# Layer 0 of a graph network: the edge kernel applied once per node, then selected per edge

## The diff under test

Preparation now applies kernel and bias to every node: `edge_table` holds 17 rows of 32 for a node (16 bond features and the bias), 3200 x 17 rows, made by TensorE, copied by ScalarE and stored to memory. An edge's message is then the sum over 17 rows of its node, weighted by its bond features and 1. In the message stage, 250 edges (a piece) share a run of 384 rows of that table, three chunks of 128. TensorE spreads the 17 weights over 384 rows, VectorE compares and multiplies in one operation per chunk (three of 1,000 columns per super), and TensorE contracts. SP reads four table starts into registers per super in place of two, and issues four table loads in place of two window loads; bonds, index and their high parts come a super ahead. Where a piece spans more than 22 nodes, the old general path is taken. `make_pairs` and the general path move into their own function.

```diff
+PIECE = 2 * EDGE_TILE
+PIECES = SUPER // PIECE
+CLOSE_CHUNKS = 3
+CLOSE_ROWS = CLOSE_CHUNKS * 128
...
-    window_table = nc.dram_tensor("window_table", (TABLE_TILES * NODE_TILE, SPLIT * 128), F32, kind="Internal").ap()
+    edge_table = nc.dram_tensor("edge_table", (NODES * ROW, D), F32, kind="Internal").ap()
...
             def _(sp):
                 sp.dma_start(rows_i[:, 0, :], by_prep(dst_rows)).then_inc(rows_loaded, 16)
+                sp.wait_ge(cols_cleared, 1)
+                for g in range(EDGE_PS):
+                    sp.dma_start(x_cols_sb[g * D:(g + 1) * D, 0:N], x_cols).then_inc(kernel_loaded, 16)
+                    sp.dma_start(node_kernel_sb[g * D:(g + 1) * D, :], node_kernel).then_inc(kernel_loaded, 16)
                 sp.dma_start(rows_i[:, 1, :], by_prep(src_rows)).then_inc(rows_loaded, 16)
                 sp.dma_start(starts[:, :], span_starts.partition_broadcast(PREP)).then_inc(rows_loaded, 16)
-
+                sp.dma_start(col_i[:, 0, :], src_cols).then_inc(cols_loaded, 16)
+                sp.dma_start(col_i[:, 1, :], dst_cols).then_inc(cols_loaded, 16)
+
+                sp.wait_ge(tiles_known, 1)
+                for to, of in ((low_dram, low), (first_dram, first_i), (spread_dram, spread), (piece_first_dram, piece_first_i), (piece_spread_dram, piece_spread)):
+                    sp.dma_start(to.rearrange("o (q c) -> (o q) c", q=PREP), of[:, :]).then_inc(prep_stored, 16)
+                sp.wait_ge(prep_stored, 80)
+                sp.dma_start(low_wide[:, :], low_dram.partition_broadcast(EDGE_TILE)).then_inc(near_loaded, 16)
+                for to, of in ((first, first_dram), (spread_row, spread_dram), (piece_first, piece_first_dram), (piece_spread_row, piece_spread_dram)):
+                    sp.dma_start(to[:, :], of).then_inc(near_loaded, 16)
                 sp.wait_ge(cleared, 1)
                 sp.dma_start(node_feats[:, 0:FULL, :], x[0:FULL * NODE_TILE, :].rearrange("(h p) d -> p h d", p=NODE_TILE)).then_inc(nodes_loaded, 16)
                 sp.dma_start(node_feats[0:TAIL, FULL, :], x[FULL * NODE_TILE:N, :]).then_inc(nodes_loaded, 16)
-                sp.dma_start(col_i[:, 0, :], src_cols).then_inc(cols_loaded, 16)
-                sp.dma_start(col_i[:, 1, :], dst_cols).then_inc(cols_loaded, 16)
-                for to, of in consts[:len(consts) // 2]:
+                for to, of in consts:
                     sp.dma_start(to, of).then_inc(consts_loaded, 16)
-                sp.wait_ge(wide_ready, 1)
-                sp.dma_start(window_table.rearrange("(h p) c -> p h c", p=NODE_TILE),
-                             x_wide[:, :, :, :, :].rearrange("p h s r d -> p h (s r d)").bitcast(F32)).then_inc(wide_stored, 16)
-                for to, of in consts[len(consts) // 2:]:
-                    sp.dma_start(to, of).then_inc(consts_loaded, 16)
-                sp.wait_ge(wide_stored, 16)
+                sp.wait_ge(rows_ready, 1)
+                sp.dma_start(by_prep(row_table[ROWS_DST, :]), pick_16[:, 0, :]).then_inc(rows_stored, 16)
+                sp.dma_start(by_prep(row_table[ROWS_DST_NEAR, :]), near_16[:, :]).then_inc(rows_stored, 16)
+                sp.dma_start(by_prep(row_table[ROWS_SRC, :]), pick_16[:, 1, :]).then_inc(rows_stored, 16)
+                sp.wait_ge(halves_ready, 2)
+                for side in range(2):
+                    for half in range(HALVES):
+                        sp.dma_start(by_prep(half_table[side, half, :]), halves[:, side, half, :]).then_inc(rows_stored, 16)
+                sp.wait_ge(rows_stored, 16 * (3 + 2 * HALVES))
+                sp.wait_ge(nodes_loaded, 32)
...
+            @block.tensor
+            def _(pe):
+                pe.wait_ge(kernel_loaded, 32 * EDGE_PS)
+                for h in range(NODE_TILES):
+                    rows = slice(h % EDGE_PS * D, (h % EDGE_PS + 1) * D)
+                    if h >= EDGE_PS:
+                        pe.wait_ge(edge_copied, h - EDGE_PS + 1)
+                    for part in range(2):
+                        here = slice(part * ROW * D // 2, (part + 1) * ROW * D // 2)
+                        last = nc.tensor.matmul(edge_ps[:, h % EDGE_PS, part, 0:ROW * D // 2], x_cols_sb[rows, h * NODE_TILE:(h + 1) * NODE_TILE],
+                                                node_kernel_sb[rows, here], start=True, stop=True)
+                    last.then_inc(edge_made, 1)
...
+                for h in range(NODE_TILES):
+                    act.wait_ge(edge_made, h + 1)
+                    nc.scalar.activation(edge_rows[:, h, :].rearrange("p (a r) -> p a r", a=2), edge_ps[:, h % EDGE_PS, :, 0:ROW * D // 2],
+                                         ACT.Copy).then_inc(edge_copied, 1)
+                    if (h + 1) % STORE_TILES == 0:
+                        tiles = slice(h + 1 - STORE_TILES, h + 1)
+                        act.wait_ge(edge_copied, h + 1)
+                        act.dma_start(edge_table.rearrange("(h p r) d -> p h (r d)", p=NODE_TILE, r=ROW)[:, tiles, :], edge_rows[:, tiles, :]).then_inc(edge_stored, 16)
...
+                step(v.tensor_reduce(piece_widest[:, :], piece_spread_row[:, :], AX.X, ALU.max))
+                step(v.tensor_scalar(is_close[:, :], piece_widest[:, :], float(CLOSE_NODES - 1), None, ALU.is_le))
...
+        def store_bonds(sp, s, slot, start):
+
+            sp.wait_ge(bond_split, s - 1)
+            sp.sem_inc(slot_free, 1)
+            at = BONDS_AT[0]
+            sp.dma_start(bond_parts_dram[:, bass.ds(start, SUPER)], bond[at:at + SPLIT * BOND, slot, :].bitcast(F32)).then_inc(bond_stored[slot], 16)
+
+        def load_bonds(sp, slot, start):
+
+            for at in BONDS_AT[:SPLIT]:
+                sp.dma_start(bond_whole[at:at + BOND, slot, :], bond_rows[:, bass.ds(start, SUPER)]).then_inc(bond_loaded[slot], 16)
+
+        def bond_low(slot):
+
+            low = bond[64:128, slot, :]
+            nc.gpsimd.tensor_tensor(low, bond_whole[64:128, slot, :], low, ALU.subtract).then_inc(bond_split, 1)
...
+        TABLE_SLOTS = 4
+        table_rows = sb(ctx, name("table_rows"), [128, TABLE_SLOTS, PIECES, CLOSE_CHUNKS, D], F32)
+        product = sb(ctx, name("product"), [128, 2, CLOSE_CHUNKS, SUPER], F32)
...
+        def fourfold_loop(engine, body):
+
+            for slot in range(TABLE_SLOTS):
+                body(slot, slot)
+            with engine.Fori(1, SUPERS // TABLE_SLOTS - 1) as r:
+                for slot in range(TABLE_SLOTS):
+                    body(r * TABLE_SLOTS + slot, slot)
+            for slot in range(TABLE_SLOTS):
+                body(SUPERS - TABLE_SLOTS + slot, slot)
...
+        def sync_close(sp):
+            def edges(s, slot):
+                start = s * SUPER if isinstance(s, int) else sp.snap(s * SUPER)
+                before = start - 2 * SUPER if isinstance(s, int) else sp.snap(s * SUPER - 2 * SUPER)
+                if not early(s, 2):
+                    store_bonds(sp, s, slot, before)
+                load_bonds(sp, slot, start)
+                if not early(s, 2):
+                    sp.wait_ge(product_done, s * CLOSE_CHUNKS - CLOSE_CHUNKS)
+                    sp.sem_inc(slot_free, 1)
+                sp.dma_start(index[:, slot, :], row_table[ROWS_DST_NEAR:ROWS_DST_NEAR + 1, bass.ds(start, SUPER)].partition_broadcast(128)).then_inc(index_loaded[slot], 16)
+
+            def rows(s, slot):
+                first_rows = [sp.value_load(piece_first[0:1, bass.ds(s * PIECES + w, 1)], min_val=0, max_val=(N - 1) * ROW) for w in range(PIECES)]
+                if not early(s, TABLE_SLOTS):
+                    sp.wait_ge(turned_done, s * CLOSE_CHUNKS - (TABLE_SLOTS - 1) * CLOSE_CHUNKS)
+                    sp.sem_inc(slot_free, 1)
+                for w in range(PIECES):
+                    sp.dma_start(table_rows[:, slot, w, :, :], edge_table[bass.ds(first_rows[w], CLOSE_ROWS), :].rearrange("(p c) d -> p c d", c=CLOSE_CHUNKS)
+                                 ).then_inc(table_loaded[slot], 16)
+
+            def body(s, slot):
+                rows(s, slot)
+                if another(s):
+                    edges(s + 1, (slot + 1) % 2)
+
+            sp.wait_ge(bond_cleared, 2)
+            edges(0, 0)
+            fourfold_loop(sp, body)
+            store_last_bonds(sp)
+
+        def vector_close(dve):
+            def body(s, slot):
+                dve.wait_ge(index_loaded[slot], times(s, slot) * 16)
+                for c in range(CLOSE_CHUNKS):
+                    dve.wait_ge(spread_done, s * CLOSE_CHUNKS + c + 1)
+                    by_group = lambda a: a.rearrange("p (k e) -> p k e", e=GROUP)
+                    nc.vector.scalar_tensor_tensor(out=by_group(product[:, slot, c, :]), in0=by_group(index[:, slot, :]), scalar=close_node[:, c:c + 1],
+                                                   in1=spread_ps[:, SUPER_GROUPS * c:SUPER_GROUPS * (c + 1), 0:GROUP],
+                                                   op0=ALU.is_equal, op1=ALU.mult).then_inc(product_done, 1)
+
```

(194 more changed lines are left out.)

234 lines of the change are left out of this document (129 added, 105 removed).

## The computation

```python
edge_index_t = jnp.stack([src, dst], axis=1)
# layer 0, with atom_features = x, bond_features = edge_attr_16 (100000 x 16)
edge_mats = (bond_features @ kernel + bias).reshape(e, d, d)          # d = 32
neighbors = atom_features[pair_indices[:, 1]]                         # x[dst]
transformed = jnp.einsum('eij,ej->ei', edge_mats, neighbors)
segment_sum(transformed, pair_indices[:, 0], num_segments=n_atoms)    # by src
```

## Baseline

| | before |
|---|---|
| median of 3 runs | 2067.26 us (2065.42 to 2069.34) |
| the profiled execution | 2067.22 us, span 2065.4 us |
| VectorE busy | 1688.8 us (82%) |
| TensorE matmul busy | 1874.1 us (91%) |
| TensorE weight loads busy | 1397.8 us (68%) |
| ScalarE busy | 1296.9 us (63%) |
| GpSimd busy | 768.8 us (37%) |
| granted TensorE clock, 120 to 600 us | 1.00 of full |
| busy in 120 to 600 us: TensorE, VectorE | 472.5 us, 436.6 us |

### Profiler output for the unedited kernel

How to read it: one execution, slowest core, us unless ns; L and a number is a source line. 1 busy time by engine, 2 the same in 40 slices (tenths; PEclk the granted TensorE clock), 3 DMA queues, 4 the chain that set the end, 5 groups by cost and what they waited for, 6 DMA issues and landing times. The chain is left out here.

```text
span 2065.4 us, 45175 instructions
## 1 busy us (share of the span) xinstructions
PE 1874.1 (91%) x12850; PEld 1397.8 (68%) x12851; DVE 1688.8 (82%) x1936; ACT 1296.9 (63%) x1885; POOL 768.8 (37%) x517
## 2 busy tenths in 40 slices
PE   0899999999998999999999995999999999999774
PEld 0455555555555999999999994666666666666674
DVE  4799999999998999999999984777777777677695
ACT  1444444444445999999999982666666666666662
POOL 0334444433331000000000004888888888888100
PEclk9999999999998999999999996999999999999655
DMA  5333333333331000000000003444444443444000
GB/s 157 112 108 112 112 112 110 112 112 107 111 109 31 1 0 0 0 0 0 0 0 0 0 0 73 95 93 94 95 95 95 94 94 91 95 95 95 3 0 9
DMA packets 116964, 135.34 MB, mean 66 GB/s; under 512 B 43663, under 2 KB 101527, under 8 KB 116934
## 3 DMA queue, kind: packets, MB, share of 16 engines
q1 hardware_dynamic: 96400, 123.40, 21.7%
q0 software_dynamic: 19200, 10.07, 3.5%
q10 hardware_dynamic: 1334, 1.51, 0.2%
HBM read 115.82 MB, written 18.63 MB: 65 GB/s over the span
## 5 line engine op out<-in xcount | busy, mean ns | idle before, releaser
L883 PE MATMUL src_sums_ps<-src_place,src_masked 125*128 125x400 f32 x3200 | 582.6, 344 | 5.7 <-DVE src_place L844 5.7
L883 PEld LDWEIGHTS src_sums_ps<-src_place,src_masked 125*128 125x128 f32 x3200 | 582.2, 189 | 6.5 <-DVE src_masked L837 6.4
L1150 DVE TENSOR_SCALAR pick_m<-index_m,node_id 128x1000 fp32r<-128x1000 int16 x550 | 424.9, 824 | 186.5 <-PE gather_ps_m L1283 174.5
L1129 POOL DMA_INDIRECT node_rows_m<-hidden_table,src_id_m x400 | 527.0, 1317 | 121.8 <-issue 116.3
L501 DVE TENSOR_TENSOR outer_m<-bond_ps_m,x_sb_m 128x1000 f32<-128x1000 f32 x400 | 470.3, 1197 | 55.6 <-PE turned_ps_m L600 46.2
L1283 PE MATMUL gather_ps_m<-pick_m,pair_parts 128*128 128x500 f32 x1300 | 392.2, 418 | 9.6 <-DVE pick_m L1150 9.6
L687 POOL TENSOR_TENSOR bond_m<-bond_whole_m,bond_m 64x1000 fp32r<-64x1000 f32 x100 | 233.2, 2332 | 350.1 <-ACT bond_m L548 350.1
L805 ACT ACTIVATE src_place<-node_iota,src_quarter_col 125x800 fp32r<-125x800 int16 x300 | 287.8, 960 | 54.3 <-PE src_sums_ps L883 54.1
L844 DVE TENSOR_SCALAR src_place<-node_iota,src_quarter_col 125x800 fp32r<-125x800 int16 x500 | 298.9, 631 | 10.6 <-PE src_sums_ps L883 3.3
L1283 PEld LDWEIGHTS gather_ps_m<-pick_m,pair_parts 128*128 128x128 f32 x1300 | 225.5, 192 | 97.1 <-issue 42.0
L644 PE MATMUL bond_ps_m<-bond_m,spread_bond_sb 128*128 128x500 f32 x800 | 274.4, 425 | 2.6 <-POOL bond_m L687 2.4
(11 more groups left out here) (136 smaller groups left out, 1714.9 us busy)
## 6 DMA issues: line engine op xcount, KB each, us to landing
index_m<-row_table SPq DMA_DIRECT2D x150, 250.0 KB, 3.3
gathered_m<-window_table SPq DMA_DIRECT2D x200, 64.0 KB, 1.8
bond_whole_m<-bond_rows SPq DMA_DIRECT2D x200, 62.5 KB, 2.4
bond_parts_dram<-bond_m SPq DMA_DIRECT2D x100, 125.0 KB, 3.0
bond_m<-bond_parts_dram SPq DMA_DIRECT2D x100, 125.0 KB
bond_m<-bond_parts_dram SPq DMA_DIRECT2D x200, 62.5 KB
mask_m<-half_table SPq DMA_DIRECT2D x100, 125.0 KB, 2.8
node_rows_m<-hidden_table,src_id_m POOLq DMA_INDIRECT x400
```

Of the source, the lines that this page charges most:

```text
L883: last = nc.tensor.matmul(sums_ps[:, a, b, 0:HALF_QUARTER], masked[:, slot, t, 2 * a:2 * a + 2, :].rearrange("p q c -> p (q c)"), place[:, ...
L1129: pool.indirect_dma_start(node_rows[:, slot, t, :], None, hidden_table, bass.IndirectOffsetOnAxis(src_id[:, at:at + 1], 0)).then_inc(rows_ ...
L1150: nc.vector.tensor_scalar(pick[:, pick_slot(h), :], index[:, slot, :], node_id[:, h:h + 1], None, ALU.is_equal).then_inc(pick_ready, 1)
```

## Expected

The prediction took SP's issuing to bound the message stage at about 6.6 us per super: 2067 + 84 for the stage + 20 for preparation = 2171, say 2170 us, 8 times in 10 between 2070 and 2240 us.

## Measured

New time over old: 1.0789, so slower.

The changed kernel takes 2229.54 us (median of four runs, 2228.43 to 2234.17) against 2068.3 us for the kernel before in the same comparison: 1.0789 times as long, with a 95% interval of 1.0772 to 1.0806. The profiled execution took 2229.53 us, its span is 2227.6 us.

What follows compares the result with a forecast made beforehand.

Steps and rivals of the forecast that it cites:

- the sync engine's queue became the limit of the message stage: Message stage: SP's issuing was to bound it at about 6.6 us per super instead of 5.76, 84 us longer.
- VectorE needs 3 x 1.20 = 3.6 us.: Message stage, per super: three operations left on VectorE, each costing what a product did, 1.20 us.
- The gap between the window loads and the next index is register work, mainly reads.: SP's queue before, 303.09 to 305.02 us: no semaphore wait, mainly reading two window starts.
- I put one read at about 0.5 us.: SP's queue: price of one start read into a register; two added reads about 1 us per super.
- the 0.2 us taken off for the longer unrolling: SP's work per super: 6.8 us, less a little for the loop unrolled four times, so about 6.6 us.
- Even if reads overlap and cost 0.1 us each, SP needs 6.0 us.: Message stage: claimed SP time per super with cheap, overlapping reads, against 5.76 us before.
- Preparation 20 us longer.: Before the message stage: making and storing the node table, with SP issuing nearly all transfers serially, adds 20 us.
- The other side, 4.0 us per super by TensorE and VectorE.: Message stage if SP's reads and issues cost far less: 1911 us total; chance of faster by over 0.2%, 0.22.
- the round through ScalarE, GpSimd, TensorE and VectorE: Rival from the experiments: a super's bonds pass four engines before buffers come free, holding 7.3 us; no chance given.
- TensorE's clock: Rival from the experiments: TensorE, granted 0.79 in the message stage against 1.00 before, is itself the limit; no chance given.
- The bytes of the table loads: Rival from the one-load experiment: these bytes hold the message stage, so 2230 us with one load too; no chance given.

## Afterwards

### Why the prediction was right, and which term it sized too small

The forecast was slower, 2170 us with a range of 2070 to 2240 us; measured were 2229.5 us, against 2068.3 us before: the forecast direction and cause, but about 60 us above the forecast and near the upper end of its range. The main cause is the one forecast: the sync engine's queue became the limit of the message stage, which is 139 of the 162 us longer span. It has to read four table starts from memory into registers and issue eight transfers per super, and that takes 7.31 us, where a super (1,000 edges) took 5.81 us before. Two numbers show it: the queue's list of waits, which held 0.85 us per super before, is empty after; and with just two more reads and two more loads put into the kernel before, that kernel took 2221 us.

- *"VectorE needs 3 x 1.20 = 3.6 us."* Right: the three operations take 1.26 us each, 3.8 us per super. The gain is real and is spent waiting: VectorE idled 364 us before them, because TensorE, GpSimd and ScalarE in turn waited for the bond loads of the sync engine.
- *The gap between the window loads and the next index is register work, mainly reads.* Right: with the starts computed instead of read (the same number of bytes, but not the edges' own rows), the gap before the table loads fell from 3.10 to 0.44 us, a super from 7.31 to 4.95 us, and the kernel to 2003.9 us.
- *"I put one read at about 0.5 us."* This is the term that was too small. It came from one unrolled super, whose gap of 1.2 us for two reads would have allowed 0.6. In the loop one read with its check is 2.66 / 4 = 0.67 us. The two added reads cost 1.34 us instead of 1.0, the two added loads 1.0 instead of 0.9, and the 0.2 us taken off for the longer unrolling weren't there: with two reads left on the queue, the gap was 1.79 us in the longer loop and 1.76 us before. So the queue's work is 7.31 us where the forecast said 6.6, and the stage grew by 139 us instead of 84.
- *"Even if reads overlap and cost 0.1 us each, SP needs 6.0 us."* This floor was wrong. It kept the full price of the two old reads. With the four values read by one multiple load without bounds checks, all four cost 0.42 us together, the gap is 0.86 us, a super takes 5.25 us, and the kernel 2033 us, less than before the change.
- *Preparation 20 us longer.* About right: the stage's first load is issued at 74.77 us instead of 50.69, 24 us later.
- *The other side, 4.0 us per super by TensorE and VectorE.* No run came near it. Without any reads the queue's own work was still about 4.7 of 4.95 us, so what the new arithmetic could reach under a lighter queue stays open.

Two rivals fell. If the round through ScalarE, GpSimd, TensorE and VectorE had held the period, the run without reads would have stayed at 2230 us, and giving ScalarE half of the reads and loads would have cost time; it gave 2061 us, 0.9957 times the kernel before (interval 0.9939 to 0.9974). If TensorE's clock had held it, the kernel before with two more reads and loads on its queue, at a granted clock of 1.00, wouldn't have been as slow, and the queue of the changed kernel would have shown waits for the engines. The bytes of the table loads don't hold it either: one issue that writes as many bytes in place of four gave 2099.7 us.

The Trainium skill says in "DMA: Bandwidth & Descriptors", under "Issuing engines are not separate DMA queues", that issuing from several engines saves only the sequencer's time to initiate a transfer, usually small against the transfer itself. What is saved is as it says, and one issue is small against its transfer here too (0.47 us, against 1.8 us from issue to landing). The sum per super isn't small against the period: four issues take 1.90 us, and moving two of them with their reads, which the sentence doesn't speak of, was worth 168 us.

### What to carry to other kernels

Count what one queue must do per step, its register reads and address arithmetic included, and set that sum beside the period before making the engines' work cheaper: here the sync engine was at 4.97 of 5.81 us already, and the page didn't count it as busy. When a step's number of separately addressed transfers doubles, price each with its read: 0.67 + 0.47 us here. The remedies that the runs showed are to share them between two queues, or to read the addresses together and unchecked where the bounds are certain by construction.

### What the runs showed of the hardware

A read of one value from on-chip memory into a register, with a check of its bounds, costs 0.67 us on the sync engine. Reads don't overlap: two on the queue made a gap of 1.79 us and four one of 3.10 us, against 0.44 us with none. By the trace's rows the load is 0.27 us of that; a load of four values takes 0.30 us, and read so, without checks, four cost 0.42 us together.

A queue can be the limit without looking full. Of the 7.12 us of one super of the changed kernel only 3.40 us are rows of transfers in the sync engine's timeline. The Trainium skill says in "Perfetto Trace Analysis", under "What "DMA-bound" means", that a kernel bound by its DMA sequencer shows a track that is solid DMA slices; this timeline differs, since the register work between the slices isn't drawn in it. The sign here was that the gaps had the same few lengths over the whole stage, and that the list of the queue's waits was empty.

TensorE's granted clock was 1.00 in the message stage before and 0.79 in the changed one, of which this is the row from 130 to 760 us (columns: the stretch, its us, busy us of TensorE, its weight loads, VectorE, ScalarE, GpSimd, the granted clock, DMA share, GB/s):

```profile
130.00:760.00 630.00, 441.81 (x2760) 186.56 (x2755) 323.03 (x259) 141.32 (x258) 198.43 (x86) 0.79 0.40 97
```

In the changed kernel TensorE stood idle for two microseconds and more 40 times between 130 and 760 us, and part of its matmuls after that ran at the lower of its two levels, 1.2 GHz: a pair of spreading matmuls took 1.20 us at one point (granted clock 0.50 from 408.80 to 410.10 us) and 0.72 us at another (1.00 from 410.80 to 411.60 us), as in these rows of its timeline:

```profile
408.86 1.20 PE L826 MATMUL spread_ps_m<-bond_m,spread_close_sb 128*128 128x500 f32 x2
...
410.87 0.72 PE L826 MATMUL spread_ps_m<-bond_m,spread_close_sb 128*128 128x500 f32 x2
```

This followed from the waiting and wasn't its cause: with the reads taken out the granted clock was 1.00 again from 130 to 550 us, and with two more reads and loads put into the kernel before, that kernel was as slow at 1.00.
